# Decoding packed 4-bit weights in four VectorE steps and one ScalarE pass instead of seven VectorE steps

## The edit

The seven steps (mask the byte, multiply by 4097, mask and shift the magnitudes, mask and shift the signs, OR, scale the low nibble, scale the high nibble) become one ScalarE pass and four VectorE steps. ScalarE reads the low byte of each word as an unsigned byte, multiplies it by 2^9 + 2^21 and writes it as a 32-bit integer, so that both half words hold the code. VectorE then masks and shifts the signs, masks the magnitudes and ORs them in one instruction, and scales as before. The ScalarE result has two buffers; `wo_hi` moves into a scratch tile to make room. Codes and scales get semaphores of their own. The decode pieces are placed anew: `steps_before` gives two steps a unit from unit 3 on, where it gave three and a half.

```diff
+SPREAD = float((1 << 9) + (1 << 21))
+MAGNITUDE, SIGN = 0x0E000E00, 0x10001000
-DECODE_STEPS = 7
+DECODE_STEPS = 4
-STEPS_AT_START = 8
+STEPS_AT_START = 5
...
-        dec_a = sb("dec_a", [P, WORDS], I32)
+        dec_a = sb("dec_a", [P, 2, WORDS], I32)
...
+            def spread(g):
+                act.wait_ge(bits_in[g], 16)
+                if g >= 2:
+                    act.wait_ge(spread_used, g - 1)
+                low_bytes = wbuf[:, g, 0, :].bitcast(U8)[:, ::4]
+                act.activation(dec_a[:, g % 2, :], low_bytes, ACT.Copy, scale=SPREAD).then_inc(spread_done, 1)
...
             norm1_out(0)
+            spread(0)
             v_high(0)
             qk_high(0)
+            spread(1)
             norm1_out(1)
             max_rows(0)
             exps(0, 0, HT)
+            spread(2)
             out_high(0)
...
+            spread(3)
             max_rows(1)
...
                 if n in (H1_UNIT, H1_UNIT + 1):
                     stage_h1(n - H1_UNIT)
+                if n % 2 == 0 and 4 <= n // 2 + 3 < GROUPS:
+                    spread(n // 2 + 3)
...
                     if s == 0:
-                        dve.tensor_scalar(dec_a[:], bits, 0xFF, None, ALU.bitwise_and).then_inc(chain, 1)
+                        dve.tensor_scalar(dec_b[:], dec_a[:, g % 2, :], SIGN, 3, ALU.bitwise_and,
+                                          ALU.logical_shift_left).then_inc(sign_done, 1)
                     elif s == 1:
-                        dve.tensor_scalar(dec_b[:], dec_a[:], 4097.0, None, ALU.mult).then_inc(chain, 1)
+                        dve.wait_ge(sign_done, g + 1)
+                        dve.scalar_tensor_tensor(dec_b[:], dec_a[:, g % 2, :], MAGNITUDE, dec_b[:],
+                                                 ALU.bitwise_and, ALU.bitwise_or).then_inc(spread_used, 1)
                     elif s == 2:
-                        dve.tensor_scalar(dec_a[:], dec_b[:], 0x70007, 9, ALU.bitwise_and,
-                                          ALU.logical_shift_left).then_inc(chain, 1)
-                    elif s == 3:
-                        dve.tensor_scalar(dec_b[:], dec_b[:], 0x80008, 12, ALU.bitwise_and,
-                                          ALU.logical_shift_left).then_inc(chain, 1)
-                    elif s == 4:
-                        dve.tensor_tensor(dec_a[:], dec_a[:], dec_b[:], ALU.bitwise_or).then_inc(chain, 1)
-                    elif s == 5:
+                        dve.wait_ge(spread_used, g + 1)
+                        dve.wait_ge(scale_in[g], 16)
                         dve.scalar_tensor_tensor(wbuf[:, g, 0, :], vals[:, :, 0], FP16_BIAS, wbuf[:, g, 1, :],
...
-                return STEPS_AT_START + 2 * n if n <= 3 else STEPS_AT_START + 6 + 7 * (n - 3) // 2
+                return STEPS_AT_START + n if n <= 3 else STEPS_AT_START + 3 + 2 * (n - 3)
...
-            decode_more(0, 4)
+            decode_more(0, 3)
             probs_low(dve, 1, 6, 7)
-            decode_more(4, STEPS_AT_START)
+            decode_more(3, STEPS_AT_START)
```

More of the change, by code:

```diff
@@ L25 @@
 I32 = mybir.dt.int32
+U8 = mybir.dt.uint8
 P = 128
@@ L106, in build_block @@
         wo = sb("wo", [P, D])
-        wo_hi = sb("wo_hi", [P, D], F32R)
+        wo_hi = ga_t[:, 0, :].bitcast(F32R)
         WOS = sb("WOS", [P, OW], F32R)
@@ L154, in build_block @@
         wmod_in = [sem("wmod_in0"), sem("wmod_in1")]
-        grp_in = [sem(f"grp_in{g}") for g in range(GROUPS)]
+        bits_in = [sem(f"bits_in{g}") for g in range(GROUPS)]
+        scale_in = [sem(f"scale_in{g}") for g in range(GROUPS)]
+        spread_done = sem("spread_done")
+        spread_used = sem("spread_used")
         out_done = sem("out_done")
@@ L214, in build_block @@
         h_lo = sem("h_lo")
+        sign_done = sem("sign_done")
+        scale_used = sem("scale_used")
         dec_done = sem("dec_done")
@@ L295, in _ @@
             for g in range(GROUPS):
-                sp.dma_start(wbuf[:, g, 0, :].bitcast(I32), packed[g]).then_inc(grp_in[g], 16)
+                sp.dma_start(wbuf[:, g, 0, :].bitcast(I32), packed[g]).then_inc(bits_in[g], 16)
                 sp.dma_start(wbuf[:, g, 1, :],
                              scales[g].unsqueeze(1).to_broadcast([P // REP, REP, WORDS])
-                             ).then_inc(grp_in[g], 16)
+                             ).then_inc(scale_in[g], 16)
             for i in range(0, TILES, 2):
@@ L659, in decode @@
             def decode(g, first=0, last=DECODE_STEPS):
-                bits = wbuf[:, g, 0, :].bitcast(I32)
-                vals = dec_a[:].bitcast(F16).rearrange("p (n e) -> p n e", e=2)
+                vals = dec_b[:].bitcast(F16).rearrange("p (n e) -> p n e", e=2)
                 if first == 0:
-                    dve.wait_ge(grp_in[g], 32)
+                    dve.wait_ge(spread_done, g + 1)
                     if g:
@@ L667, in decode @@
                 for s in range(first, last):
-                    if s:
-                        dve.wait_ge(chain, steps[0])
-                    steps[0] += s < DECODE_STEPS - 1
                     if s == 0:
-                        dve.tensor_scalar(dec_a[:], bits, 0xFF, None, ALU.bitwise_and).then_inc(chain, 1)
+                        dve.tensor_scalar(dec_b[:], dec_a[:, g % 2, :], SIGN, 3, ALU.bitwise_and,
+                                          ALU.logical_shift_left).then_inc(sign_done, 1)
                     elif s == 1:
-                        dve.tensor_scalar(dec_b[:], dec_a[:], 4097.0, None, ALU.mult).then_inc(chain, 1)
+                        dve.wait_ge(sign_done, g + 1)
+                        dve.scalar_tensor_tensor(dec_b[:], dec_a[:, g % 2, :], MAGNITUDE, dec_b[:],
+                                                 ALU.bitwise_and, ALU.bitwise_or).then_inc(spread_used, 1)
                     elif s == 2:
-                        dve.tensor_scalar(dec_a[:], dec_b[:], 0x70007, 9, ALU.bitwise_and,
-                                          ALU.logical_shift_left).then_inc(chain, 1)
-                    elif s == 3:
-                        dve.tensor_scalar(dec_b[:], dec_b[:], 0x80008, 12, ALU.bitwise_and,
-                                          ALU.logical_shift_left).then_inc(chain, 1)
-                    elif s == 4:
-                        dve.tensor_tensor(dec_a[:], dec_a[:], dec_b[:], ALU.bitwise_or).then_inc(chain, 1)
-                    elif s == 5:
+                        dve.wait_ge(spread_used, g + 1)
+                        dve.wait_ge(scale_in[g], 16)
                         dve.scalar_tensor_tensor(wbuf[:, g, 0, :], vals[:, :, 0], FP16_BIAS, wbuf[:, g, 1, :],
-                                                 ALU.mult, ALU.mult).then_inc(chain, 1)
+                                                 ALU.mult, ALU.mult).then_inc(scale_used, 1)
                     else:
+                        dve.wait_ge(scale_used, g + 1)
                         dve.scalar_tensor_tensor(wbuf[:, g, 1, :], vals[:, :, 1], FP16_BIAS, wbuf[:, g, 1, :],
@@ L762, in _ @@
             normc(0)
-            decode(0, 0, 1)
             gamma_beta(0)
-            decode(0, 1, 4)
+            decode(0, 0, 2)
             rotate(0)
@@ L774, in _ @@
             link(dve.tensor_tensor(wo[:], bank(WO_B, D), ga_b[:], ALU.mult))
-            link(dve.tensor_copy(wo_hi[:], wo[:]))
-            dve.scalar_tensor_tensor(WOS[:, 0:D], wo_hi[:].bitcast(F32), cst[:, C_WM:C_WM + 1], wo[:],
+            link(dve.tensor_copy(wo_hi, wo[:]))
+            dve.scalar_tensor_tensor(WOS[:, 0:D], wo_hi.bitcast(F32), cst[:, C_WM:C_WM + 1], wo[:],
                                      ALU.mult, ALU.add).then_inc(wo_ready, 1)
-            decode(0, 4, 5)
+            decode(0, 2, 3)
             row_max(0, 0, HT)
@@ L784, in _ @@
             compress(1)
-            decode(0, 5, 6)
+            decode(0, 3)
             normc(1)
-            decode(0, 6)
             probs_low(dve, 0, 0, 1)
@@ L791, in _ @@
             decode(1, 0, 2)
+            probs_low(dve, 0, 3, HT)
             decode(1, 2, 3)
-            probs_low(dve, 0, 3, HT)
-            decode(1, 3, 5)
             out_stack(0)
@@ L805, in _ @@
             probs_low(dve, 1, 2, 3)
-            decode(1, 5)
+            decode(1, 3)
             full_h0()
```

## What the kernel has to compute

```python
def dequant_nvfp4(W_packed, scales, block=32):
    low = W_packed & 15
    high = W_packed >> 4 & 15
    idx = jnp.stack([low, high], axis=-1).reshape(N, -1)
    vals = NVFP4_LUT[idx]      # 0 .5 1 1.5 2 3 4 6 and the same negative
    vals = vals.reshape(N, K // block, block) * scales[:, :, None]
    return vals.reshape(N, K)
...
Wg, Wu, Wd = (dequant_nvfp4(...) for gate, up, down)    # 2048x256, 2048x256, 256x2048
gate = jnp.einsum('th,nh->tn', xt, Wg)
up = jnp.einsum('th,nh->tn', xt, Wu)
gelu = jnp.tanh(0.7978845608028654 * (gate + 0.044715 * gate ** 3)) * gate * 0.5 + gate * 0.5
out = jnp.einsum('tn,hn->th', gelu * up, Wd)
```

## Where the time went without the edit

| | before |
|---|---|
| median of 3 runs | 239.03 us (237.35 to 239.88) |
| profiled execution, span from first to last instruction | 236.0 us (a time of its own beside the span is not recorded) |
| TensorE matmul / weight load busy | 200.2 us (85%) / 159.2 us (67%) |
| VectorE busy | 162.0 us (69%) |
| ScalarE busy | 84.9 us (36%) |
| GpSimd busy | 105.7 us (45%) |
| mean granted TensorE clock, share of full speed | 0.951 |

### Profiler output for the unedited kernel

The page is one execution under the profiler, slowest core; times in us unless marked ns, Lnnn a source line. Parts: engine busy times, 40 slices in busy tenths (PEclk is TensorE's granted clock), DMA queues, the critical chain, the costliest instruction groups (busy, mean ns, idle before and its releaser), DMA issues. The chain is left out here.

```text
span 236.0 us, 3087 instructions
## 1 busy us (share of the span) xinstructions
PE 200.2 (85%) x1064; PEld 159.2 (67%) x1064; DVE 162.0 (69%) x265; ACT 84.9 (36%) x143; POOL 105.7 (45%) x78
## 2 busy tenths in 40 slices
PE   7797896997679575977786969997989999999992
PEld 2483584754458355766675858886769888888991
DVE  1676978779799999999999991259583333333334
ACT  2100405151757231415160507743614535525230
POOL 4430418060517563665775928646235256236200
PEclk9979975699999999999999799999999999999997
DMA  6999765200000000000000000000020000000002
GB/s 193 342 288 212 201 202 178 99 3 0 0 0 1 0 3 0 1 0 0 1 3 0 0 0 3 0 0 0 0 92 0 3 0 0 0 0 0 3 0 89
DMA packets 5645, 11.31 MB, mean 48 GB/s; under 512 B 544, under 2 KB 2752, under 8 KB 5632
## 3 DMA queue, kind: packets, MB, share of 16 engines
q1 hardware_dynamic: 5216, 10.82, 15.5%
q10 hardware_dynamic: 416, 0.33, 0.6%
HBM read 10.09 MB, written 1.05 MB: 47 GB/s over the span
## 5 line engine op out<-in xcount | busy, mean ns | idle before, releaser
L853 PE MATMUL ps<-H,WS 128*128 128x512 f32 x384 | 97.2, 397 | 18.9 <-DVE wmod_sb L707 16.7
L853 PEld LDWEIGHTS ps<-H,WS 128*128 128x128 f32 x384 | 69.6, 189 | 36.9 <-DVE wmod_sb L707 21.0
L853 PEld LDWEIGHTS ps<-WS,IS 128*128 128x128 f32 x384 | 50.9, 194 | 4.2 <-issue 2.1
L853 PE MATMUL ps<-WS,IS 128*128 128x256 f32 x384 | 52.2, 287 | 1.5 <-DVE wmod_sb L707 1.3
L404 ACT ACTIVATE IS<-wmod_sb 128x512 fp32r<-128x512 f32 x32 | 20.2, 632 | 85.3 <-DVE wmod_sb L707 52.0
L495 POOL TENSOR_TENSOR WS<-wbuf,WS 128x1024 fp32r<-128x1024 f32 x16 | 40.4, 2526 | 8.9 <-ACT WS L385 8.9
L500 POOL TENSOR_TENSOR WS<-wbuf,WS 128x512 fp32r<-128x512 f32 x16 | 22.9, 1433 | 39.8 <-ACT WS L392 39.8
L707 DVE TENSOR_TENSOR wmod_sb<-ps,wmod_sb 128x512 f32<-128x512 f32 x32 | 22.0, 687 | 26.6 <-PE ps L853 22.2
L277 POOL TENSOR_TENSOR IS<-wmod_sb,IS 128x512 fp32r<-128x512 f32 x14 | 20.7, 1479 | 27.8 <-ACT IS L404 25.6
L277 DVE TENSOR_TENSOR IS<-wmod_sb,IS 128x512 fp32r<-128x512 f32 x18 | 12.8, 710 | 24.9 <-ACT IS L404 24.2
L398 ACT ACTIVATE wmod_sb<-ps 128x512 f32<-128x512 f32 x32 | 18.8, 586 | 6.4 <-PE ps L853 6.4
(11 more groups left out here) (117 smaller groups left out, 215.3 us busy)
## 6 DMA issues: line engine op xcount, KB each, us to landing
wbuf<-packed SPq DMA_DIRECT2D x8, 384.0 KB
wbuf<-scales SPq DMA_DIRECT2D x8, 384.0 KB
xres<-x SPq DMA_DIRECT2D x2, 512.0 KB, 6.2
wmod_sb<-wmod SPq DMA_DIRECT2D x1, 1024.0 KB, 10.5
out<-xres SPq DMA_DIRECT2D x4, 256.0 KB, 2.2
wmod_sb<-wmod SPq DMA_DIRECT2D x1, 512.0 KB, 6.6
rope_sb<-rope SPq DMA_DIRECT2D x1, 512.0 KB, 11.1
cst<-consts SPq DMA_DIRECT2D x1, 322.0 KB, 4.9
```

Source lines behind the costliest of these rows:

```text
L853: return pe.matmul(o, lhsT, rhs, start=start, stop=stop)
```

## On the chip

Change in run time: -8.5%.

The changed kernel takes 219.01 us (median of 4 runs, 217.7 to 221.72), the kernel before 239.45 us in the same comparison: a ratio of 0.9151, 95% interval 0.9083 to 0.9219. Some executions of the kernels here run 1.5% or more longer, at a lower granted clock: the medians count them, the ratios and intervals do not. The profiled execution took 217.7 us, with a span of 215.9 us (236.0 before).

What follows compares the result with a forecast made beforehand. The prediction took VectorE to bound the first half of the feed-forward, with TensorE as floor: 239.0 us less 11.5 (10.5 from five loop groups, 1 from three earlier ones) gives 227.5 us, 8 times in 10 between 222 and 234.

Steps and rivals of the forecast that it cites:

- That VectorE binds in the first half of the feed-forward, and TensorE is the floor: First half of the feed-forward, 100 to 112 us: VectorE busy 11.77 of 12 us, TensorE 8.60; floor 8.6 us a group.
- 10.5 us from five groups decoded in the loop: Five groups decoded wholly inside the feed-forward loop, each 2.1 us shorter: 5 x 2.1 = 10.5 us gained.
- 1 us from the three groups ahead of the loop: Three groups decoded during attention, where ScalarE, now fuller, sets part of the order: only 1 us gained for them.
- The price of a dropped step, 0.89 and 1.05 us: VectorE's decode of a group: two of the three dropped single-source steps average 0.89 and 1.05 us, 1.94 together.
- the one left out: Third dropped single-source VectorE step of a group, left out of the sum; 2.1 us a group taken in all.
- the collisions: VectorE steps lengthened beside GpSimd's subtraction, as an OR of 3.04 us; fewer expected, but the worst two-source ones remain.
- ScalarE's pass costs nothing in the loop: ScalarE's added pass of 768 elements a group, estimated at 0.8 us, charged nothing; ScalarE busy 4.34 of 12 us.
- The way to a slower kernel: Spreads fall into ScalarE's chains, all eight add 0.8 us, GpSimd keeps VectorE's old pace: 245.4 us; slower given 0.05.

## Afterwards

### Why the prediction was right in its direction and wrong in its size

The main cause: decoding on VectorE lay on the path from the attention on, for all eight groups, and its steps lasted far longer than their own work, for the most part because they waited inside for GpSimd. The forecast counted five of the eight groups in full, and the others at almost nothing. The seven steps held VectorE for 65.7 us; at the 0.56 us of an undisturbed single-source step and 0.96 us of a two-source step they would need 8 x (4 x 0.56 + 3 x 0.96) = 41.0 us, so 24.7 us were waiting. With most of GpSimd's subtraction of the weights cut, the same seven steps held VectorE for 53.0 us: 12.7 of the 24.7 us go with that work. For the rest there is only the timeline, no run: in the kernel before, 23 of the 56 steps last over 0.1 us longer than their own work, and each of the 23 began while a tensor instruction of GpSimd was running. The four steps held VectorE for 42.9 us, 27.5 us work and 15.4 us waiting. Of the 22.8 us freed, 20.1 us came off the span.

Point by point:

- **That VectorE binds in the first half of the feed-forward, and TensorE is the floor.** Right. The five groups of units 1 to 11 went from 11.37 to 8.98 us each, near the 8.6 us that had been read as the floor. With groups 3 to 7 alone put back to seven steps, the loop returned to 57.05 us from 44.89 and the kernel to 234.73 us.
- **10.5 us from five groups decoded in the loop.** Nearly right: 11.95 us between units 1 and 11, at 2.39 us a group. The forecast had read 2.4 us a group as what TensorE's floor lets through, and then took 2.1.
- **1 us from the three groups ahead of the loop, which "overlap attention, where ScalarE, now fuller, sets part of the order".** This is the step that failed: those groups were taken as nearly hidden. The traces show 8.3 us gained before the product of unit 0, about 7 of them decode, as told below. With these three groups alone put back to seven VectorE steps, the kernel took 225.49 us instead of 219.01 and that product came at 81.49 us instead of 72.43. ScalarE was not what set the order there: between the row maxima and unit 0 VectorE was busy 21.58 of 23.59 us in the kernel before, and its decode pieces took 12.7 us there against 6.8 us after, 5.9 us less, of which 4.95 us show. For ScalarE VectorE waited 1.59 us there in both kernels, and 0.73 us more in the changed one, just ahead of unit 0. 10.5 + 1 became 11.75 + 8.3.
- **The price of a dropped step, 0.89 and 1.05 us.** Too low, which the loop does not show because its gain stopped at TensorE's floor (TensorE busy 43.24 of its 44.89 us). Over the eight groups the decode became 22.8 us shorter, 2.85 us a group: 2.49 us are the three dropped steps, the one left out included, and 0.51 us came because the fused step lasts 1.38 us where the OR, whose price it was given, had lasted 1.89 us. The means of before held the waits for GpSimd without saying so; as a term of their own the collisions were named but not priced. The larger part of the gain hangs on them: with GpSimd's subtraction of the weights cut, the kernel with seven steps took 223.75 us, and the changed one 216.14. So the change is worth 7.6 us without that work beside it and 20 us with it: without it, the loop of seven steps already ran at 8.9 us a group, close to TensorE's floor.
- **ScalarE's pass costs nothing in the loop.** Right: it takes 0.84 us, TensorE is busy 12.00 of 12 us in the stretch from 100 to 112 us, and moving the spread back to VectorE made the kernel 14.9 us slower (233.91 us). That move takes away two VectorE steps; the fused mask and OR, which takes away one, gave 5.0 us without it.
- **The way to a slower kernel**, with GpSimd keeping VectorE at its old pace, did not occur.

Of the 8.3 us, the first 3.4 us (up to the row maxima) have two parts. VectorE's decode there shrank from 8.8 to 6.3 us, and TensorE's clock was at its lower level for 13.7 us instead of 17.1. The run with groups 3 to 7 alone put back, which has the changed kernel's VectorE steps up to there, tells them roughly apart: with 17.1 us at the lower clock it reached the row maxima at 54.85 us, against 57.18 before and 53.79 in the changed kernel. The changed kernel with GpSimd's subtraction cut, also with 17.1 us at the lower clock, reached them at 55.31 us. That puts some 2 us down to the decode and the rest, a little over 1 us, to the clock, by one execution of each.

### What to carry to other kernels

Price a step of a saturated engine by what it lasts in the stretch, waits for a neighbour included, and count all places where that engine has no idle time, not only the loop that looks bound: work that "overlaps" another stage is hidden only if the engine that does it has gaps there. Where GpSimd works beside VectorE, taking a step away from VectorE takes away its work and its collisions; here merging two steps into one gave 5.0 us, and moving two more to ScalarE on top of that gave 14.9 us. To learn how much of a gain is contention, cut the neighbour's work in both kernels and compare the differences.

### What the runs showed of the hardware that was not expected

**A collision is decided by a fraction of a microsecond and costs two.** The last step of group 2 took 0.95 us in the changed kernel, where it began at 70.01 us, 0.02 us ahead of a small GpSimd instruction and well ahead of the weight subtraction at 71.25:

```profile
70.01 0.95 DVE L703 SCALAR_TENSOR_TENSOR wbuf<-dec_b,wbuf 128x768 f32<-128x768 f16 x1
...
70.03 1.26 POOL L259 TENSOR_TENSOR PL<-PF,PH 128x128 fp32r<-128x128 f32 x1 [2.08 <-PE ps L864]
```

In the kernel with only groups 3 to 7 put back, that small instruction came first and took 0.47 us; VectorE's step began 0.24 us after the start of the weight subtraction behind it and took 3.15 us. So GpSimd is held up too (0.47 against 1.26 us): its 128x1024 subtraction lasts 2.35 us at 48.92 us of the kernel before, where no such step runs beside it, and 3.12 us beside the last step of a group in the loop of the changed kernel. VectorE's product of a unit, which reads one operand from PSUM, took 676 to 693 ns in all 32 instances of the kernel before, with GpSimd beside it or not.

**A fused integer step with two sources costs what a plain one does.** The masked OR takes 0.96 us undisturbed for 768 elements, as the plain OR did, and a mask with shift of one source takes 0.55 us. The Trainium skill, "VectorE: DVE Perf Modes", section "Mode 2×_2P — use both read ports for one tensor", says that an operation with one SBUF source may run at twice the rate by using both read ports, and one with two tensors may not; 0.55 against 0.96 us, a factor of 1.7 for whole instructions, agrees.

**How long TensorE's clock stays low differs from one execution to the next.** In both kernels it fell from 2.4 to 1.2 GHz (1.00 to 0.50 granted) in the attention, during or just after a run of very small products (128x1 and 128x32). Before, it stayed there from 32.1 to 45.8 us, with TensorE waiting 1.23 us for VectorE in between; after, from 33.3 to 40.1 us. One-microsecond stretches of the changed kernel, in the columns of the stretches above (the clock is the third figure from the end):

```profile
33.00:34.00 1.00, 1.00 (x8) 0.74 (x6) 0.90 (x5) 0.00 (x0) 0.00 (x0) 0.65 0.52 203
...
36.00:37.00 1.00, 0.75 (x4) 0.40 (x4) 0.63 (x1) 1.00 (x3) 1.00 (x2) 0.50 0.53 206
37.00:38.00 1.00, 1.00 (x7) 0.75 (x5) 0.91 (x2) 0.76 (x2) 1.00 (x2) 0.50 0.51 194
38.00:39.00 1.00, 1.00 (x4) 0.81 (x4) 1.00 (x3) 0.66 (x2) 1.00 (x2) 0.50 0.52 203
39.00:40.00 1.00, 1.00 (x5) 0.53 (x4) 0.97 (x4) 0.17 (x2) 1.00 (x1) 0.50 0.51 197
40.00:41.00 1.00, 1.00 (x6) 0.84 (x5) 1.00 (x1) 1.00 (x3) 0.41 (x1) 0.94 0.52 200
```

It rose at 40.1 us, with TensorE busy 1.00 in each microsecond from 37 us on. The shorter stretch is not shown to come from the change: with the same VectorE steps up to there, the clock was low from 31.6 to 41.9 us in the run with groups 3 to 7 put back and from 32.5 to 42.8 us in the changed kernel with GpSimd's subtraction cut, and with the old steps from 35.1 to 45.4 us in the run with groups 0 to 2 put back. An earlier low stretch went the other way: 15.1 to 18.5 us before, 12.8 to 19.6 us in the changed kernel.
